# A hybrid transformer layer on one core: the gated delta rule written out without a loop, with the weight split moved and new orders on the engines

### What does this kernel compute?

```python
qkvz = (hidden_states @ W_qkvz).reshape(Bb, Ss, NUM_K, 2 * DK + 2 * RATIO * DV)
...
conv = jax.lax.conv_general_dilated(x, conv_weight[:, None, :], (1,), 'VALID', feature_group_count=x.shape[1], ...)
mixed = jax.nn.silu(jnp.transpose(conv, (0, 2, 1)))
...
def step(state, inp):
    qt, kt, vt, gt, bt = inp
    state = state * jnp.exp(gt)[..., None, None]
    pred = jnp.einsum('bhk,bhkv->bhv', kt, state)
    delta = (vt - pred) * bt[..., None]
    state = state + kt[..., None] * delta[..., None, :]
    out = jnp.einsum('bhk,bhkv->bhv', qt, state)
    return (state, out)
...
core = core * jax.lax.rsqrt(var + EPS) * norm_weight * jax.nn.silu(z)
return core.reshape(Bb, Ss, VAL_DIM) @ W_out
```

### Which lines change?

- The loop over rounds and its barriers are gone: 66 slots stand one after another in one block, and the semaphores are cleared once behind it. Clearing takes one instruction for a range of semaphores instead of one for each.
- A wait for work of an earlier slot, which a barrier covered where it reached back into the round before, now names the step. The copy of a head's factors and the scaling of its output weights stand in the slot before the head's first.
- The weights are split in two parts: the columns of q, k and the two v blocks (4 x 128), and those of the two z blocks (2 x 128). The first part of the next head is split inside the last slot of a head (item W0, after the projection of v1), the second inside the first slot of a head (item W1).
- On VectorE a tap of the convolution of q, k and v0 can be an item of its own. The three taps of q stand ahead of and behind "c qs.1"; the three of k move from ahead of the inverse's first item S to between its levels; those of v0 are spread.
- On TensorE both halves of "c qs" stand together, the projection of v1 moves from behind v0 to between the inverse's levels T0 and P1, and the transposes kt and kc come later.
- On GpSimd the scaling of the state (ss) comes ahead of BH, BL comes later, and PT is the last item.

```diff
 def clear(nc, sems):
 
-    for s in sems:
-        nc.gpsimd.sem_clear(s)
+    nums = sorted(set(s.num for s in sems))
+    while nums:
+        n = 1
+        while n < len(nums) and nums[n] == nums[0] + n:
+            n += 1
+        nc.gpsimd.sem_clear(range(nums[0], nums[0] + n))
+        nums = nums[n:]
     nc.all_engine_barrier()
...
+    part = lambda half: slice(4 * P, WCOLS) if half else slice(0, 4 * P)
+
+    def split_hi(act, half):
+        nc.scalar.activation(wh[:, :, part(half)], wr[:, :, part(half)], ACT.Copy).then_inc(M["w_hi"].handle, 1)
+
+    def split_lo(pool, h, half):
+        M["w_hi"].wait(pool, h, half + 1)
+        nc.gpsimd.tensor_tensor(wl[:, :, part(half)], wr[:, :, part(half)], wh[:, :, part(half)].bitcast(F32), ALU.subtract
+                                ).then_inc(M["w_lo"].handle, 1)
+
...
         elif name in ("z0", "z1"):
             h = int(name[1])
+            M["w_hi"].wait(pe, s.head, 2)
+            M["w_lo"].wait(pe, s.head, 2)
...
@@ -781,6 +798,13 @@
                 M["u_mm"].wait(act, s.k, N_AT + h + 1)
                 M["dl_mm"].wait(act, s.chain, h + 1)
                 nc.scalar.activation(u1[:, s.two, hs(h), :], b3(ybank[h]), ACT.Copy).then_inc(M["u_next"].handle, 1)
+        elif name in ("W0", "W1"):
+            half = int(name[1])
+            h = s.head if half else s.head + 1
+            if s.c == (0 if half else CHUNKS - 1) and 0 < h < NUM_K:
+                act.wait_ge(w_loaded, 16 * (h + 1))
...
             own = M["conv_own"]
-            for j in range(1, TAPS):
+            for j in (halves if len(halves) == 1 else range(1, TAPS)):
                 if j > 1:
                     own.wait(dve, s.k, (TAPS - 2) * blk + j - 1)
...
                                         ).then_inc(M["s_scaled"].handle, 1)
+        elif name in ("W0", "W1"):
+            half = int(name[1])
+            h = s.head if half else s.head + 1
+            if s.c == (0 if half else CHUNKS - 1) and 0 < h < NUM_K:
+                M["pm_mm"].wait(pool, s.k - half, USE["z1" if half else "v1"] + 1)
+                split_lo(pool, h, half)
...
     ORDER = {engine: [item.split() for item in order.replace("\n", " ").split("|")] for engine, order in dict(
-        tensor="""c ks|p q|c qs.0|i D|i KK|p k|p v0|p v1|c qs.1|c dl.0|i E|c dl.1|i P0|c o.0|i T0|c o.1|i P1|
-            p sum|i T1|c s.0|i P2|c s.1|i T2|p z0|i P3|p kt|i T3|c gt.0|i P4|c gt.1|i T4|c out.0|i P5|i TR0|
-            c out.1|i T5|p z1|p kc|i TR1|i F|p vt0|p vt1|i N""",
-        vector="""c ks|c qs.0|p qc|i KK|i B|p kc_|c qs.1|p qg|c dl.0|i S|p kg|c dl.1|i V0|i P0|c o.0|c o.1|i V1|i P1|
-            p v0c|p sum|i V2|i P2|c s|i V3|i P3|c ga|i V4|i P4|p v0g|p v1c|i P5|p z0|p kt|p v1g|p z1|i F|c out""",
-        scalar="""p q|p q0|i D|p k|p k0|p qt|p kt_|p sqq|p v0|p v00|p sqk|i T0|c osq.0|i T1|p v1|c osq.1|i T2|
-            p v10|i T3|p v0t|c gt|i T4|p z0|p v1t|i TR0|i T5|p z1|i TR1|p kc|p vt0|p vt1|i N""",
-        gpsimd="""p q|i D0|p k|i BH.0|p v0|i BH.1|i BL.0|c ss|c d2.0|i BL.1|c d2.1|i PT.0|c ro.0|p v1|c ro.1|i PT.1|
-            p sum""").items()}
-
-    def slots(engine, stage, runs, extra, order):
-        for slot, run in enumerate(runs):
-            extra(engine, slot)
+        tensor="""c ks|p q|c qs|i D|i KK|p k|c dl.0|p v0|c dl.1|i E|c o.0|i P0|c o.1|i T0|p v1|i P1|c s.0|i T1|
+            c s.1|i P2|i T2|p sum|i P3|p z0|i T3|c gt.0|i P4|c gt.1|i T4|c out.0|i P5|i TR0|c out.1|i T5|
+            p kt|p z1|i TR1|i F|p kc|p vt0|p vt1|i N""",
+        vector="""c ks|c qs.0|p qc.1|c qs.1|p qc.2|p qc.3|i KK|i B|c dl.0|c dl.1|p qg|i S|i V0|c o.0|i P0|p kc_.1|c o.1|
+            i V1|i P1|p kc_.2|p kc_.3|c s.0|i V2|c s.1|i P2|p kg|p v0c.1|i V3|p sum|i P3|p v0c.2|p v0c.3|i V4|c ga.0|i P4|
+            c ga.1|p v0g|i P5|p z0|p v1c|p kt|p v1g|p z1|i F|c out""",
+        scalar="""p q|p q0|p W1|i D|p k|p k0|p qt|p v0|p sqq|i T0|c osq.0|i T1|p kt_|c osq.1|i T2|p sqk|p v00|p v1|p W0|i T3|
+            p v10|p v0t|p z0|c gt|i T4|i TR0|p v1t|i T5|p z1|i TR1|p kc|p vt0|p vt1|i N""",
+        gpsimd="""p q|i D0|p k|p v0|p W1|c ss|i BH.0|i BH.1|p v1|c d2|i BL.0|c ro.0|i BL.1|c ro.1|p sum|p W0|i PT""").items()}
+
+    def slots(engine, stage, extra, order):
+        for t in range(STEPS + 2):
+            extra(engine, t)
+            run = {strand: Step(t - back) for strand, back in (("p", 0), ("i", 1), ("c", 2)) if 0 <= t - back < STEPS}
             for strand, name in order:
                 if strand in run:
-                    name, _, half = name.partition(".")
...
+                    name, _, part = name.partition(".")
+                    stage(engine, name, run[strand], (int(part),) if part else range(HALVES))
+
+    def head_at(t, back):
+
+        h, off = divmod(t + back, CHUNKS)
+        return h if off == 0 and 0 <= h < NUM_K else -1
+
+    with nc.Block() as block:
+        @block.sync
+        def _(sp):
+            sp.dma_start(wr[:, :, :], w_in[0, :, :, :]).then_inc(w_loaded, 16)
+            sp.dma_start(nwt[:, :], nw_in).then_inc(nw_loaded, 16)
+            sp.dma_start(wor[:, :, :], wout_in[0, :, :, :]).then_inc(wo_loaded, 16)
+            for h in range(1, NUM_K):
+                M["w_hi"].wait(sp, h - 1)
+                M["w_lo"].wait(sp, h - 1)
+                sp.dma_start(wr[:, :, :], w_in[h, :, :, :]).then_inc(w_loaded, 16)
+                M["wo_ready"].wait(sp, h - 1)
+                sp.dma_start(wor[:, :, :], wout_in[h, :, :, :]).then_inc(wo_loaded, 16)
+            sp.wait_ge(nw_loaded, 16)
+            sp.wait_ge(wo_loaded, 16 * NUM_K)
+            sp.wait_ge(w_loaded, 16 * NUM_K)
...
-    S = STEPS_A_BODY
...
-    row_of = lambda n: n // CHUNKS - 1
-    weights_of = lambda k: (k - 2) // CHUNKS if k >= 2 else -1
-
-    def body(i, last=False):
-        total = S if last else S + 2
-        runs = []
-        for k in range(S):
-            run = {"c": Step(k, k, fact=row_of(k), project=k - 2, invert=k - 1, wo=row_of(k))}
-            if k + 1 < total:
-                run["i"] = Step(k + 1, k, fact=row_of(k + 1), project=k - 1, chain=k - 1)
-            if k + 2 < total:
-                run["p"] = Step(k + 2, k, fact=row_of(k + 2), weights=weights_of(k), chain=k)
-            runs.append(run)
-        block_of(runs, i, last=last)
-        clear(nc, handles)
-
-    with nc.Fori(0, NUM_K // 2 - 1) as i:
-        body(i)
-    body(NUM_K // 2 - 1, last=True)
...
+                if t and head_at(t, 1) > 0:
+                    scale_wo(act, head_at(t, 1))
+            slots(act, act_stage, extra, ORDER["scalar"])
...
+            def row(pool, h):
+                for m in ("ga_ready", "d2_ready", "qs_ready", "d1_ready", "r_ready", "s_scaled"):
+                    M[m].wait(pool, CHUNKS * (h - 1) - 1)
+                nc.gpsimd.tensor_copy(tabk[:, h % 2, :], tab[:, h, :]).then_inc(M["fact_ready"].handle, 1)
...
+                if t and head_at(t, 1) > 0:
+                    row(pool, head_at(t, 1))
+            slots(pool, pool_stage, extra, ORDER["gpsimd"])
+
+        @block.tensor
+        def _(pe):
+            slots(pe, pe_stage, lambda e, t: None, ORDER["tensor"])
+
+        @block.vector
+        def _(dve):
+            slots(dve, dve_stage, lambda e, t: None, ORDER["vector"])
```

More of the change, by code:

```diff
@@ L30 @@
 RING = 2
-STEPS_A_BODY = 2 * CHUNKS
+STEPS = NUM_K * CHUNKS
 LEAF = 32
@@ L410, in delta_rule @@
         pm_mm=11, raw_ready=4, halo_ready=4, tap_ready=4, conv_ready=4, conv_own=8, tanh_ready=4, gated=4, squared=2, sums_read=1,
-        rk_ready=1, rk_own=2, kt_ready=1, kc_ready=1, z_tanh=2, z_ready=2, v_ready=2, w_hi=1, w_lo=1, fact_ready=1, wo_ready=1,
+        rk_ready=1, rk_own=2, kt_ready=1, kc_ready=1, z_tanh=2, z_ready=2, v_ready=2, w_hi=2, w_lo=2, fact_ready=1, wo_ready=1,
         gm_ready=2, d_mm=2, et_ready=2, kk_mm=2, kqm_ready=2, bn_ready=2, bh_ready=2, bl_ready=2, pt_ready=2,
@@ L450, in delta_rule, with __init__ @@
     class Step:
-        def __init__(self, n, k, fact=-1, weights=-1, project=-1, invert=-1, chain=-1, wo=-1):
+        def __init__(self, n):
             self.c = n % CHUNKS
@@ L458, in __init__ @@
             self.two = n % 2
[L459 to L462, removed]
+            self.head = n // CHUNKS
+            self.par = self.head % 2
+            self.k = n
+            self.chain = n - 2
     def bank_free(eng, s, use):
@@ L482, in pe_stage @@
             if blk == 0:
-                M["w_hi"].wait(pe, s.weights, 1)
-                M["w_lo"].wait(pe, s.weights, 1)
+                M["w_hi"].wait(pe, s.head, 1)
+                M["w_lo"].wait(pe, s.head, 1)
             bank_free(pe, s, name)
@@ L535, in pe_stage @@
         elif name == "KK":
-            M["kc_ready"].wait(pe, s.project)
-            M["gated"].wait(pe, s.project, 1)
+            M["kc_ready"].wait(pe, s.k)
+            M["gated"].wait(pe, s.k, 1)
             for h in halves:
@@ L662, in pe_stage @@
                 M["qs_ready"].wait(pe, s.k, h + 1)
```

(112 more changed lines are left out.)

### What did one profiled run look like?

How to read it: one execution, slowest core, us unless ns; L and a number is a source line. 1 busy time by engine, 2 the same in 40 slices (tenths; PEclk the granted TensorE clock), 3 DMA queues, 4 the chain that set the end, 5 groups by cost and what they waited for, 6 DMA issues and landing times. The chain is left out here.

```text
span 5107.6 us, 115745 instructions
## 1 busy us (share of the span) xinstructions
PE 4345.9 (85%) x46054; PEld 3512.6 (69%) x46054; DVE 3308.5 (65%) x6041; ACT 1936.2 (38%) x4093; POOL 1883.2 (37%) x2065
## 2 busy tenths in 40 slices
PE   4788888888888888888888888689998688699998
PEld 4677677677677677677677677577787344477777
DVE  3777777777777777777777778454555455354454
ACT  2444444444444444444444444222222233122222
POOL 1343444344354343444434434233332211133332
PEclk8888898888888888888888889699999789599999
DMA  1000000000000000000000000000000000000000
GB/s 37 4 10 8 4 10 8 4 10 8 4 10 8 4 10 8 4 10 8 4 10 2 10 2 2 30 17 26 26 15 17 1 1 1 30 27 16 27 15 17
DMA packets 20856, 59.67 MB, mean 12 GB/s; under 512 B 4176, under 2 KB 11216, under 8 KB 18128
## 3 DMA queue, kind: packets, MB, share of 16 engines
q1 hardware_dynamic: 20304, 52.09, 3.0%
HBM read 49.98 MB, written 2.10 MB: 10 GB/s over the span
## 5 line engine op out<-in xcount | busy, mean ns | idle before, releaser
L812 DVE SCALAR_TENSOR_TENSOR d_cv<-d_raw,d_tabk,d_cv 128x512 f32<-128x512 f32 x768 | 689.6, 898 | 85.8 <-ACT d_cv L720 67.7
L995 POOL TENSOR_TENSOR d_bh<-d_gm,cf 128x512 f16<-128x512 f32 x128 | 194.5, 1519 | 1117.2 <-DVE d_gm L861 1117.2
L1520 POOL TENSOR_TENSOR f_eil<-f_ea,f_eih 128x512 fp32r<-128x512 f32 x256 | 330.1, 1291 | 711.0 <-ACT f_eih L1489 711.0
L1580 DVE SCALAR_TENSOR_TENSOR f_ea<-f_eth,f_bank 128x512 f32<-128x512 f32 x256 | 176.2, 688 | 468.8 <-ACT f_eth L1503 468.8
L1503 ACT ACTIVATE f_eth<-f_bank 128x512 f32<-128x512 f32 x256 | 153.0, 598 | 794.5 <-PE f_bank L222 794.5
L222 PE MATMUL f_bank<-f_xh,f_guh 128*128 128x512 f32 x1024 | 415.4, 406 | 33.5 <-PEq L112 19.9
L222 PE MATMUL f_bank<-f_xl,f_guh 128*128 128x512 f32 x1024 | 407.0, 397 | 0.0
L222 PE MATMUL f_bank<-f_xh,f_gul 128*128 128x512 f32 x1024 | 403.9, 394 | 0.0
L222 PE MATMUL a_bank<-a_xh,a_wh 128*128 128x512 f32 x512 | 234.2, 457 | 140.6 <-issue 116.2
L1535 PE MATMUL f_bank<-f_dph,f_eih 128*128 128x256 f32 x1024 | 331.6, 324 | 13.7 <-POOL f_eil L1520 13.7
L710 ACT ACTIVATE d_raw<-a_bank 128x512 f32<-128x512 f32 x256 | 151.8, 593 | 425.0 <-PE a_bank L222 423.9
(11 more groups left out here) (305 smaller groups left out, 12321.3 us busy)
## 6 DMA issues: line engine op xcount, KB each, us to landing
f_gur<-in_gu SPq DMA_DIRECT2D x16, 1024.0 KB, 4.9
a_wr<-in_w SPq DMA_DIRECT2D x16, 768.0 KB, 4.2
f_dpr<-in_dp SPq DMA_DIRECT2D x16, 512.0 KB, 5.7
a_wor<-in_wout SPq DMA_DIRECT2D x16, 256.0 KB, 4.0
x<-in_x SPq DMA_DIRECT2D x1, 2048.0 KB, 8.4
f_sel<-in_sel SPq DMA_DIRECT2D x16, 128.0 KB, 2.1
out_x<-x SPq DMA_DIRECT2D x1, 2048.0 KB, 7.5
b_wr<-in_wqk SPq DMA_DIRECT2D x1, 1024.0 KB, 4.8
```

What stands on the lines that cost most here:

```text
L812: m = nc.vector.scalar_tensor_tensor(y, raw[:, blk, :, j:j + P], tap(s.par, blk, j), y, ALU.mult, ALU.add)
L995: nc.gpsimd.tensor_tensor(bh[:, hs(h), :], bn[:, hs(h), :], tile_of(core.ident, HU), ALU.add).then_inc(M["bh_ready"].handle, 1)
L1520: nc.gpsimd.tensor_tensor(il[:, g, :], a3[:, m % 2, :], ih[:, g, :].bitcast(F32), ALU.subtract).then_inc(M["il"].handle, 1)
L1580: nc.vector.scalar_tensor_tensor(a1[:, m % 2, :], th[:, m % 2, :], 1.0, bank[m % 2][:, :], ALU.add, ALU.mult).then_inc(M["a1"].handle, 1)
```

### How long did it take before?

| what | value |
|---|---|
| median of 3 runs | 5112.02 us (5110.07 to 5112.17) |
| the profiled execution's own time | 5109.28 us |
| its span in the trace | 5107.6 us |
| TensorE matmuls busy | 4345.9 us (85%) |
| VectorE busy | 3308.5 us (65%) |
| ScalarE busy | 1936.2 us (38%) |
| GpSimd busy | 1883.2 us (37%) |
| mean granted TensorE clock | 0.885 of full |
| output weights of the first loop round requested, and inputs of the stage after the delta rule | at 169.52 us and 3290.37 us of the span |

### Faster or slower?

Change in run time: +6.3%.

The changed kernel takes 5432.36 us (median of 4 runs, 5429.32 to 5439.06) where the kernel before takes 5111.05 us in the same job (5109.48 to 5112.17). The ratio is 1.0631, 95% interval 1.0612 to 1.0649: it is 6.3% slower, and the forecast was 4.9% faster.

A forecast was written before the change was run, and what follows sets the result against it. No engine was held full in the delta rule: chains of short pieces between engines set each slot, plus split and barrier interruptions. 5112 - 195 - 55 = 4862 us; predicted 4860 us, 8 times in 10 between 4780 and 4950 us.

The forecast's parts named there:

- The split and the barriers cost 217 us, all on the path, and nine tenths come back: Delta rule: fifteen weight splits in the loop (148 us) and eight barrier places (69 us); 195 us expected back.
- the difference of 9.9 us: VectorE slots in the delta rule: 54.6 us with a weight split, 44.7 us without; taken as one split's cost.
- The new orders give 0.9 us per slot: Inside delta-rule slots: chain and inverse's seed go before k's taps; 0.9 us estimated in each of 62 slots, 55 us.
- The wait of 2.30 us in front of the delta product: TensorE idle before the inverse, for work behind VectorE's three taps of k (3.98 us); 0.9 us of it counted as gain.
- the 55 us that I had counted on: Total gain forecast from the new orders inside the delta rule's slots: an estimated 0.9 us in each of 62.
- The strongest way to the other side is that the taps of k stretch the levels, 5150 us: Rival: inverse's levels set the slot; 3.98 us more taps in 64 slots, 255 against 217 us saved; chance of slower 0.05.
- The clearing of semaphores by range: Clearing semaphores by range was forecast to give a few us.

### Why was the prediction wrong?

The prediction was 4860 us (4780 to 4950 us) with 0.94 for faster; measured are 5432.36 us against 5111.05 us.

**The main cause of the outcome.** In the same new structure the new orders took 5432.36 us and the old orders 5042.74 us: the orders cost 390 us, and the structure gave 67 us. The new orders pushed three things into TensorE's path late in each slot, where the inverse passes from engine to engine. The first two concern ga, the gating of the output on VectorE. It was put behind VectorE's transpose V4 of the inverse, while TensorE's queue has its consumer, the transpose gt, ahead of the inverse's next level P4; and GpSimd's work (the product PT, the low part of the split, the next slot's D0) was put beside it, which makes it slower (the 4 instructions of its first half took 2.55 to 3.26 us, and 1.10 us when GpSimd was held). TensorE's wait for ga rose from 102.2 to 364.4 us. With ga put back ahead of V4 alone the kernel took 5328.02 us; with GpSimd held until ga was done alone, 5284.58 us; with both 5109.96 us, 322 us of the loss. Part of that is no loss by the orders: the old orders in the new structure gained 84 us too when GpSimd was held. The third thing is z0 on ScalarE, a gate's activation, put ahead of the copies that TensorE's output product and the level P5 read: with it put back too the kernel took 4963.57 us, another 146 us.

**Half clock adds to each wait.** A matmul group of out takes 3.78 us after the waits and 1.99 us without them; the granted clock of a slot is 0.81 where it was 0.92. 0.50 and 1.00 are the two levels, 1.2 and 2.4 GHz, and a slot after the change spends some 20 us at the lower one, in a stretch that begins soon after TensorE stood idle: it waits 2.01 and then 1.06 us around P2, and from 1115 us of the trace to 1134.7 us, through the waits for ga, the granted clock is 0.50. The Trainium skill, "TensorE: Matmul & The Clock Gate", Part 1, section "What's actually happening", says that throttled is the default and activity releases it; the rows agree: the clock is 1.00 again from 1135 us on, behind the matmuls of out. The busy time tells a part of the size: from 170 us of the trace to the end of the delta rule TensorE's matmuls, the same ones, are busy for 2745.6 us where it was 2660.2 us, 85 us more, and it stands idle for 259 us more. I have not separated further what the clock costs from the waits that bring it about.

**"The split and the barriers cost 217 us, all on the path, and nine tenths come back."** This step failed in its size. With the old orders in the new structure the kernel took 5042.74 us: 67 us came back. The pauses themselves did go. But the split, the copy of factors and the barrier had kept GpSimd off VectorE while ga ran: in the kernel before, ga took 2.18 us in those four of eight slots that end in front of one of them, and 3.74 to 3.83 us in the others. The slot without a split that I compared with (44.7 us) was one of the first kind, and the slot with a split (54.6 us) one of the second, so the difference of 9.9 us was not the split's alone; a slot of the second kind without a split takes 46.4 us (1145.63 to 1192.06 us of the trace), so this error is 1.7 us a split, some 26 us in all. Without the interruptions no slot had that shelter: ga took 2.76 to 5.74 us in all of them, the most where the moved split fell on it as well. With the structure, the old orders and GpSimd held until ga was done the kernel took 4958.65 us, 153 us better than before. That is nearer to what the step had promised, but not shown to be all the structure's: the same wait in the kernel before, where ga was slow in half of the slots, was not run.

**"The new orders give 0.9 us per slot."** This is the step that failed and turned the sign: they cost 390 us, some 6 us in each of 64 slots. The wait of 2.30 us in front of the delta product did go, and the first level of the inverse started 1.6 us earlier, though 1.4 us of that is the projection of v1, which only moved behind it. I followed the new order only up to there. Behind it the level P2 and the sums of squares wait (2.01 and 1.06 us) while VectorE does the last tap of k and the update of the state, which was put ahead of P2 as well, and behind the level T3 the three things above take 13.1 us for a stretch that took 5.1 us in half of the slots before and 8.2 us in the other. I had read the four queues one by one and not item against item: ga behind V4 on one and gt ahead of P4 on the other stand plainly in the diff. With ga and z0 back in their places and GpSimd held, the new orders (4963.57 us) and the old ones (4958.65 us) are level: the 55 us that I had counted on did not come either.

**"The strongest way to the other side is that the taps of k stretch the levels, 5150 us."** The direction was the one that came, and the stretching is in the trace: TensorE waited 128.4 us in front of P2 where it was 2.1 us. It is not what made the loss: with the taps put back ahead of the inverse that wait fell to 51.9 us, and yet the kernel took 5544.64 us, 112 us more; TensorE then waited 94.3 us for the delta product, which stood behind the taps.

**The clearing of semaphores by range** was put at a few us; the stages behind the delta rule are 14.6 us shorter, and their own code is otherwise as before. In the nine traces with that clearing they take 1793 to 1806 us, in the one without it 1817 us. It was not tried by itself.

Open: why the old orders with GpSimd held still have two slots in four of 48.0 and 51.3 us, what the kernel before would take with the same wait, and what the stretch around P2 would give if its waits were taken away. None was tried.

### What carries over to other kernels?

When an order is changed on several in-order engines, take each item that moved and lay it beside its consumer's queue: if it now stands behind something that needs a round trip, and its consumer stands ahead of that round trip's next step, expect TensorE or whoever consumes it to wait, whatever the sum of work. When a barrier or a stall is to be removed, look at which engine it holds back and what runs undisturbed for that reason; here one wait added to GpSimd was worth 84 to 218 us in three kernels. A cost read as the difference of two slots is only good if the slots differ in nothing else: compare the durations of the same instructions in both first.

### What did the runs show of the hardware?

- Eight VectorE instructions of 128x128 with both tensor inputs in SBUF took 2.18 us with GpSimd idle, 3.75 us with 2.22 us of a GpSimd tensor_tensor beside them, 5.74 us with 4.3 us and 5.63 us with 5.2 us of such work beside them. The loss is 0.7 to 0.8 us for each us of overlap, large enough that to delay GpSimd made the kernel faster.
- The kernel with the old orders in the new structure spread over 52 us from run to run (5014.50 to 5066.46 us), the kernel before over 6 us. Its slots come in lengths of 44.5 to 51.0 us (granted clock 0.96 in the shortest, 0.82 to 0.87 in the three others). Its two shorter runs have a mean granted clock of 0.889, its two longer ones 0.880 and 0.883, so the spread may be the clock's; this was not shown.
